# Mask tiles turned by ScalarE, loop turns beside an output product, output products one by one

### What is the reference?

```python
# x: 4096 x 512, adj: 4096 x 4096 of 0 and 1, 8 heads of 64
h = relu(layernorm(x));  x = x + gnn_attention(h, adj, W, a_dst)      # layer 0
h = relu(layernorm(x))                                               # layer 1:
keys, queries, values = (einsum('nj,hjk->hnk', h, W) for W in (Wks, Wqs, Wvs))
atts = einsum('hqk,hmk->hqm', queries, keys) / 8
atts = softmax(atts - 1e16 * (1 - adj), axis=-1)
x = x + einsum('hqm,hmk,hko->qo', atts, values, Wo)
```

### Which lines change?

ScalarE turns the OWN mask tiles, one tile four steps ahead of its first use, in place of VectorE, which did up to three in a row. The loops of TensorE, ScalarE, VectorE and GpSimd now end at the ring place of a block's first output product and not at the block's end. Output products come after steps 20, 22, 26 and 28 in place of two after 20 and two after 27. OWN tile 21 becomes 17, since OWN steps have to be second in their group of two.

```diff
-OWN = (5, 9, 11, 15, 19, 21, 25, 29, 31)
+OWN = (5, 9, 11, 15, 17, 19, 25, 29, 31)
...
-        FLIP = (0, 2, 9, 17)
+        LEAD = 4
...
-        after = {20: (0, 1), 27: (2, 3)}
+        after = {20: 0, 22: 1, 26: 2, 28: 3}
...
+        TURN = ring.index(("output", 0)) // TOGETHER * TOGETHER
...
         # GpSimd
-            with pool.Fori(0, NB) as qb:
...
+            turn = sum(1 for kt in SHARED if 0 < kt <= ring[TURN][1])
+            sums(0, 0, PAIRS * POOL_ADDS)
+            sums(1, 0, turn)
+            with pool.Fori(1, NB - 1) as qb:
+                sums(qb, turn, PAIRS * POOL_ADDS)
+                sums(qb + 1, 0, turn)
+            sums(NB - 1, turn, PAIRS * POOL_ADDS)
...
         # ScalarE
+            def flip(qb, kt):
+
+                act.wait_ge(mask_in[kt // KC], 16 * (qb + 1))
+                nc.scalar.activation(mask[:, :, kt, :], mask[:, :, kt, :], ACT.Copy, bias=float(EDGE_BYTE), scale=-1.0).then_inc(flipped, 1)
...
+                    if k + LEAD in OWN:
+                        flip(qb, k + LEAD)
...
-            exps(0, True)
-            with act.Fori(1, NB) as qb:
-                exps(qb, False)
+            exps(0, True, range(len(ring)))
+            exps(1, False, range(TURN))
+            with act.Fori(1, NB - 1) as qb:
+                exps(qb, False, range(TURN, len(ring)))
+                exps(qb + 1, False, range(TURN))
+            exps(NB - 1, False, range(TURN, len(ring)))
...
         # VectorE
-            def flip(qb, c):
-
-                dve.wait_ge(mask_in[c], 16 * (qb + 1))
-                for kt in OWN:
-                    if kt // KC == c:
-                        words = mask_words[:, :, kt, :]
-                        nc.vector.tensor_scalar(words, words, -1.0, 257.0 * EDGE_BYTE, ALU.mult, ALU.add).then_inc(flipped, 1)
...
-                    if k in FLIP:
-                        flip(qb, FLIP.index(k))
+                    if r == 0 and kt % KC == 0:
+                        dve.wait_ge(mask_in[kt // KC], 16 * (qb + 1))
...
         # VectorE's and TensorE's loops are cut at TURN in the same way as ScalarE's
```

More of the change, by code:

```diff
@@ L136, in graph_layers @@
         mask_float = part(wide, 64 * KB, 16 * KB, FP8).rearrange("p (t k n) -> p t k n", t=TB, k=NT)
-        mask_words = part(wide, 64 * KB, 16 * KB, mybir.dt.uint16).rearrange("p (t k n) -> p t k n", t=TB, k=NT)
         pool_sum = part(work, 16 * KB, 4 * KB, F32).rearrange("p (h n) -> p h n", h=2)
@@ L251, in graph_layers @@
             ring.append(("scores", k))
-            for r in after.get(k, ()):
-                ring.append(("output", r))
+            if k in after:
+                ring.append(("output", after[k]))
         TOGETHER = 2
         assert len(ring) % SB == 0 and len(ring) % TOGETHER == 0
+        assert all(at % TOGETHER == 1 for at, (kind, k) in enumerate(ring) if kind == "scores" and k % NT in OWN)
+        TURN = ring.index(("output", 0)) // TOGETHER * TOGETHER
         def projected(g, idx, s):
@@ L500, in _, with sums @@
             pool.sem_inc(pool_added, POOL_ADDS)
-            with pool.Fori(0, NB) as qb:
-                for r in range(PAIRS):
+            def sums(qb, begin, end):
+                for at in range(begin, end):
+                    r, n = at // POOL_ADDS, at % POOL_ADDS + 1
                     pair = PAIRS * qb + r
[L504 to L513, removed]
+                    k = r * NT + SHARED[n]
+                    pool.wait_ge(p_masked, STEPS * (qb + 1) + k + 1)
+                    if n == 1:
+                        pool.wait_ge(sums_joined, pair + 1)
+                        nc.gpsimd.tensor_tensor(pool_sum, prob[:, (shared_place(k) - 1) % PB, :, :],
+                                                prob[:, shared_place(k) % PB, :, :], ALU.add).then_inc(pool_added, 1)
+                    else:
+                        pool.wait_ge(pool_added, POOL_ADDS * (pair + 1) + n - 1)
+                        nc.gpsimd.tensor_tensor(pool_sum, pool_sum, prob[:, shared_place(k) % PB, :, :], ALU.add).then_inc(pool_added, 1)
+            turn = sum(1 for kt in SHARED if 0 < kt <= ring[TURN][1])
[5 more added lines that the diff above has]
+            sums(NB - 1, turn, PAIRS * POOL_ADDS)
         @block.scalar
@@ L671, in attention_high, with exps @@
                 nc.scalar.copy(ot_pair[:, r, 0, :], bank[7]).then_inc(ot_high, 1)
-            def exps(qb, first):
-                for at, (kind, k) in enumerate(ring):
+            def flip(qb, kt):
+                act.wait_ge(mask_in[kt // KC], 16 * (qb + 1))
+                nc.scalar.activation(mask[:, :, kt, :], mask[:, :, kt, :], ACT.Copy, bias=float(EDGE_BYTE), scale=-1.0).then_inc(flipped, 1)
+            def exps(qb, first, places):
+                for at in places:
+                    kind, k = ring[at]
                     if kind == "output":
                         continue
+                    if k + LEAD in OWN:
+                        flip(qb, k + LEAD)
                     act.wait_ge(s_ready, STEPS * (qb + 1) + k + 1)
@@ L1036, in add_x1, with masks @@
                                                op0=ALU.mult, op1=ALU.add).then_inc(out_ready, 1)
-            def masks(qb, first):
-                for at, (kind, k) in enumerate(ring):
+            def masks(qb, first, places):
+                for at in places:
+                    kind, k = ring[at]
                     if kind == "output":
@@ L1068, in masks @@
                             attention_low(*done)
-            masks(0, True)
-            with dve.Fori(1, NB) as qb:
-                masks(qb, False)
+            masks(0, True, range(len(ring)))
+            masks(1, False, range(TURN))
+            with dve.Fori(1, NB - 1) as qb:
+                masks(qb, False, range(TURN, len(ring)))
+                masks(qb + 1, False, range(TURN))
+            masks(NB - 1, False, range(TURN, len(ring)))
             join(NB - 1, PAIRS - 1)
@@ L1330, in gather, with attention @@
                     denominators(of - 1, PAIRS - 1)
-            def attention(qb, first):
-                for at in range(0, len(ring), TOGETHER):
+            def attention(qb, first, places):
+                for at in places:
                     for a in range(at, at + TOGETHER):
@@ L1341, in attention @@
                         gather(qb, first, a)
-            attention(0, True)
-            with pe.Fori(1, NB) as qb:
-                attention(qb, False)
+            attention(0, True, range(0, len(ring), TOGETHER))
+            attention(1, False, range(0, TURN, TOGETHER))
+            with pe.Fori(1, NB - 1) as qb:
+                attention(qb, False, range(TURN, len(ring), TOGETHER))
+                attention(qb + 1, False, range(0, TURN, TOGETHER))
+            attention(NB - 1, False, range(TURN, len(ring), TOGETHER))
             for at in range(-TOGETHER, 0):
```

### Where does the old version spend its time?

The page is one execution under the profiler, slowest core; times in us unless marked ns, Lnnn a source line. Parts: engine busy times, 40 slices in busy tenths (PEclk is TensorE's granted clock), DMA queues, the critical chain, the costliest instruction groups (busy, mean ns, idle before and its releaser), DMA issues.

```text
span 3003.7 us, 51825 instructions
## 1 busy us (share of the span) xinstructions
PE 2870.0 (96%) x17728; PEld 1091.0 (36%) x17728; DVE 1965.9 (65%) x2226; ACT 1826.4 (61%) x1728; POOL 1745.9 (58%) x796
## 2 busy tenths in 40 slices
PE   7879999998999799999999999999999999999998
PEld 3435555554444223333323323323323332332332
DVE  7883333332444477877777777786777776787776
ACT  3442222222222478768868867886876885887785
POOL 0200000000222488879879978887987996898786
PEclk9989999998999999999999999999999999999999
DMA  7236665652001100100100010010010001001000
GB/s 213 84 124 207 192 196 188 197 168 78 32 36 38 50 4 8 39 26 5 44 26 5 19 40 15 12 33 25 8 40 26 5 26 40 8 12 38 23 1 22
DMA packets 95145, 176.64 MB, mean 59 GB/s; under 512 B 27728, under 2 KB 44112, under 8 KB 93904
## 3 DMA queue, kind: packets, MB, share of 16 engines
q1 hardware_dynamic: 94928, 173.83, 17.9%
HBM read 127.14 MB, written 46.66 MB: 58 GB/s over the span
## 4 chain that ended last, share of the span: by engine, by line
PE 83%; DVE 6%; issue 5%; POOL 2%; ACT 2%; DMA 1%; SPq 0%; DVEq 0%; ACTq 0%; POOLq 0%
PE bank L1292 27%; PE score L1256 21%; PE score L1141 14%; PE score L1220 6%; PE score L1270 5%; PE score L1208 3%; PE score L1276 3%; POOL work L513 2%; DVE work L1056 2%; ACT score L685 1%; PE score L1112 1%; PE score L1126 1%; PE bank L1126 1%; PE bank L1301 1%; DVE nodes L845 1%
## 5 line engine op out<-in xcount | busy, mean ns | idle before, releaser
L513 POOL TENSOR_TENSOR work<-work 128x1024 f32<-128x1024 f32 x672 | 1583.7, 2357 | 191.5 <-DVE work L1056 144.7
L685 ACT ACTIVATE score<-score,small 128x1024 f32<-128x1024 f32 x1024 | 1186.0, 1174 | 322.5 <-PE score L1256 301.9
L1056 DVE TENSOR_TENSOR work<-score,wide 128x1024 f32<-128x1024 f32 x736 | 883.7, 1220 | 156.9 <-ACT score L685 126.3
L1256 PE MATMUL score<-wide 64*128 64x512 f16 x6144 | 760.1, 378 | 52.7 <-DVE work L1056 45.3
L1292 PE MATMUL bank<-work,nodes 128*64 128x512 f32 x2944 | 736.7, 604 | 11.1 <-DVE work L1056 10.9
L1256 PEld LDWEIGHTS score<-wide 64*128 64x128 f16 x6144 | 254.5, 94 | 718.2 <-issue 232.7
L495 POOL TENSOR_TENSOR wide<-wide 128x512 bf16 (+1 forms) x64 | 66.4, 1038 | 769.4 <-issue 575.9
L1141 PE MATMUL score<-wide,work 128*128 128x512 f16 x2048 | 486.8, 378 | 13.6 <-DVE wide L849 13.6
L1006 DVE SCALAR_TENSOR_TENSOR work<-score,work 128x1024 f32<-128x1024 f32 x256 | 313.2, 1223 | 218.6 <-ACT score L685 218.6
L684 ACT ACTIVATE wide<-score,small 128x1024 f32<-128x1024 f32 x288 | 346.7, 1204 | 102.1 <-PE score L1270 80.3
L1292 PE MATMUL bank<-wide,nodes 128*64 128x512 f32 x1152 | 296.1, 593 | 0.0
(11 more groups left out here) (114 smaller groups left out, 1789.4 us busy)
## 6 DMA issues: line engine op xcount, KB each, us to landing
work<-in_adj_dram SPq DMA_DIRECT2D x128, 512.0 KB, 4.4
adjt_dram<-work SPq DMA_DIRECT2D x32, 512.0 KB, 5.2
wide<-adjt_dram SPq DMA_DIRECT2D x32, 512.0 KB, 3.5
nodes<-in_x_dram SPq DMA_DIRECT2D x8, 1024.0 KB, 12.7
work<-in_x_dram SPq DMA_DIRECT2D x32, 256.0 KB, 3.9
x_dram<-nodes SPq DMA_DIRECT2D x32, 256.0 KB, 4.1
q_dram<-wide SPq DMA_DIRECT2D x32, 256.0 KB, 2.0
wide<-q_dram SPq DMA_DIRECT2D x32, 256.0 KB, 2.6
```

The costliest lines, as they stand in the source:

```text
L513: nc.gpsimd.tensor_tensor(pool_sum, pool_sum, prob[:, shared_place(k) % PB, :, :], ALU.add).then_inc(pool_added, 1)
L685: nc.scalar.activation(sc, sc, ACT.Exp, bias=neg_shift, scale=alpha).then_inc(s_exp, 1)
L1056: nc.vector.tensor_tensor(prob[:, place % PB, :, :].rearrange("p h (t n) -> p h t n", t=TB), score[at % SB][:, :, :].rearrange("p h (t n) ...
L1256: last = nc.tensor.matmul(score[buf][:, e, :], keys[rows, ks, r, kt * P:(kt + 1) * P], qs[r][rows, s, :], start=n == 0, stop=n == 2 and kt ...
```

### What were the times without the change?

| what | before |
|---|---|
| time, median of 3 runs | 3008.54 us (3006.86 to 3011.27) |
| time of the profiled execution | 3005.51 us |
| its span in the profile | 3003.7 us |
| PE (TensorE matmul) busy | 2870.0 us, 96% |
| DVE (VectorE) busy | 1965.9 us, 65% |
| ACT (ScalarE) busy | 1826.4 us, 61% |
| POOL (GpSimd) busy | 1745.9 us, 58% |
| PE's share of the chain that ended last | 83% |
| mean granted TensorE clock | 0.986 |

### What was predicted before the run?

TensorE sets the attention's pace (83% of the chain of waits); 37 us of mask waits less 5 to 8 us kept gives 30, less 7 to 10 us for ScalarE nets about 20: 2988 us, range 2974 to 3003.

### Faster or slower?

The edit saved 1.1% of the run time.

The kernel after takes 2974.24 us (median of 4 runs, 2973.41 to 2974.73) against 3007.7 us of the kernel before beside it; the ratio is 0.9887, 95% interval 0.987 to 0.9904. It is 1.13% faster, some 34 us, at the very low edge of the range that was given.

A forecast was written before the change was run, and what follows sets the result against it.

The forecast's parts named there:

- the bunch of 2.64 us: VectorE, at a block's start: turns three mask tiles in one go of 2.64 us; PE waits 2.51 us behind them.
- 37 us of waits for masks: TensorE in attention: 28.7 us before score products plus 8.3 us before value products; most should go.
- ScalarE falls about 1 us behind in each block, 7 to 10 us in all: ScalarE in attention: turning tiles and the attention copy put it about 1 us behind per block, costing 7 to 10 us.
- 20 us of 30: Whole attention: 30 us to gain from masks and turns, about 20 us net after ScalarE's lag.
- one group's sum, 3.5 us: ScalarE, two steps with one own tile: 2 x 1.17 + 1.20 = 3.5 us, close to PE's pace of some 3.7 us.
- flips of 0.59 us: ScalarE: a turned tile costs about 0.59 us, like its 128x512 copy; nine make 5.3 us in a block's first pair.
- The strongest way to the other side: Own tiles 15, 17, 19: ScalarE lags another 1 us in all 32 pairs, ending near 3020 us; slower by over 0.2%: 0.08.
- TensorE's own loop turn: PE's own turn and the start of a pair, where the joined sum is needed, keep some 5 to 8 us.
- The loop turn: ScalarE's and VectorE's turns move beside the first output product's 12 PE matmuls; with the flips, 30 us to gain.
- The output products: Attention: set one by one they starve ScalarE less, but PE hardly waits there, so counted as nothing.

### Why was the prediction right in direction and too small in size?

**The main cause.** The kernel got faster because VectorE no longer turns mask tiles in bunches of three. Moving the flips to ScalarE alone, with loops and output products left as they were, gave 2974.13 us, a ratio of 0.9887 to before; the whole change gave 2974.24 us and the same 0.9887. Putting the bunches back in the changed kernel cost 21 us (2995.12 us). A bunch of three held up a mask product by 2.6 to 3.05 us, and TensorE, which has three score slots and is busy 96% of the time, waited 2.51 us for it at a block's start and 1.38 us near the first output product. Behind three of the seven waits of 2.51 us the granted clock also fell to 0.50 for some 3 us; with the flips moved alone these falls went too, and TensorE's busy time in the attention fell by 5.6 us.

**Why the bunch was dear.** It is not its work. A flip takes 0.22 us where GpSimd is idle; one that began beside a GpSimd addition of 2.39 us ended with it after 2.37 us. With the bunch set one step earlier, while GpSimd waited for the join, its three tiles took 0.49 us in place of 2.64 us, and the kernel took 2999.04 us, about 10 us less. The Trainium skill, page "SBUF — State Buffer", section "SBUF: two separate sides", says that VectorE and GpSimd share one pair of ports as an exclusive lock, which the one that comes second waits for through the whole instruction, and that a VectorE instruction in a two-port mode needs it; by that rule a flip that begins just behind an addition lasts about as long as the addition, and the trace agrees, with 2.37 us beside the addition and 0.22 us away from it. That this flip runs in such a mode no run here shows by itself. Bunching was the second half of the fault: turned one by one on VectorE a flip still took up to 1.56 us, but the slack of its step took it up, and the kernel took 2977.22 us. The attention was then as long as with the flips on ScalarE (1931.4 and 1931.3 us in the profiled executions), so the gain came from taking the bunches apart and hardly from the other engine.

**What the prediction had right.** It found the bunch of 2.64 us and the 2.51 us behind it, and said that most of 37 us of waits for masks would go. They went, and more: counted over all the attention, waits for VectorE fell from 60.3 to 12.7 us. The 37 us were read from 1300 us on and left out 10.6 us in the first two blocks.

**The step that failed.** "ScalarE falls about 1 us behind in each block, 7 to 10 us in all" was taken off the gain, which left 20 us of 30. It was worked out from one group's sum, 3.5 us against TensorE's pace of 3.7 us, with flips of 0.59 us on top. The flips took 0.62 us, so their size was right, and ScalarE does come near its limit: in the first 35 us of a block it is busy 32.2 us. But TensorE was busy 35.0 of the same 35 us, so it waited for nobody, and its waits name ScalarE in no trace. The same flips on VectorE, one by one, left the attention just as long (1931.4 us beside 1931.3). So the term measured 0 us when the flips were moved alone. In the whole change two waits, of 0.76 and 0.86 us at two of the five loop turns, may hang on it, as the mask products that TensorE waits for there come themselves behind ScalarE. Without the term the forecast would have been about 2978 us. The strongest way to the other side, ScalarE falling behind at own tiles 15, 17 and 19 in all pairs, did not come: TensorE does not wait for it in any pair.

That the rest of the sum then comes near 34 us is in part luck. Two further errors worked against each other: the waits left out in the first two blocks and the falls of the clock made the gain larger than was counted, and TensorE's own loop turn, counted within 5 to 8 us, took 14.8 us of idle time and brought falls of the clock of its own.

**The loop turn.** The prediction counted it as a gain beside the output product and left 5 to 8 us for TensorE's own turn and the joins. In the kernel as measured, the turn lost: with all loops turned at the block's end again it took 2964.66 us, about 10 us less. TensorE stood 2.5 to 3.1 us after the first two matmuls behind each turn, and behind four of the five the granted clock then fell from 1.00 to 0.50, so that the output product behind took 3.7 to 4.5 us and not 2.76. With 128 idle instructions at the start of TensorE's program, which shift where the loop's head lies, the stalls and these falls were gone and the same kernel took 2963.1 us. The idle instructions themselves delayed TensorE's first matmul from 13.2 to 23.9 us, so the 11 us won are some 20 us less in the attention and some 10 us more ahead of it. By the whole time this kernel is hardly to be told from the one that turns at the block's end (2963.1 and 2964.66 us); in the attention of the profiled executions it is 12 us shorter (1910.5 and 1922.8 us). So the idea of turning beside the output product holds where the stall is away, by one trace each. The Trainium skill, page "Runtime: NRT & Kernel Launch", section "Instruction fetch mechanics", says that instructions come in blocks of 256 and that a taken branch out of the blocks at hand stalls until its target's block is fetched; a head just ahead of a block's end would then run a few instructions and stand again for the next block. The two matmuls and the 2.55 us behind them fit that, and the shift by half a block took them away; where the head lies within a block was not measured, so this cause is argued and not shown.

**The output products.** They were counted as nothing. With the stall shifted away, the old order took 2967.56 us and the new one 2963.1 us, a few microseconds (3.0 us within the attention), by waits of 0.30 and 0.67 us a block in the trace. Moving own tile 21 to 17 was never run alone and may have brought some microseconds too.

So the balance: the flips brought 34 us. The turn, the output products and own tile 17 together brought nothing in the kernel as measured: with the stall gone they take a further 20 us out of the attention, and as the loop's head lies, the stall and the slow clock behind it eat all of that.

### What carries over to other kernels?

A short VectorE instruction beside a GpSimd stream can last as long as GpSimd's instruction: read its least and greatest duration, not its mean, and set such instructions one at a time, several steps ahead of their use, or where GpSimd waits. When a long loop turns on the engine that bounds the kernel, look at the rows just behind the turn; if it stands with nothing to wait for, shift the loop's head with idle instructions before the plan of the loop is judged. Count what the idle instructions cost: 128 of them at the start of TensorE's program put its first matmul off by 10.7 us here, half of what the shift won. And read a term of waits over the whole stage, not from some way into its second block. A term for an engine that falls behind by a microsecond has to be set against its idle time in the same stretch before it is subtracted.

### What did the runs show of the hardware?

- VectorE's 128x256 uint16 flip took 0.21 to 2.37 us for the same work, as GpSimd was idle or in an addition of some 2.36 us; ScalarE's flip of the same tile, 128x512 bytes, took 0.62 to 0.64 us, beside the same additions too.
- TensorE's loop turn cost 2.8 to 3.7 us of idle time at one place of the loop's head and 0.2 to 0.75 us after a shift of 128 instructions, with the same work around it. With the 128 semaphore increments that made the shift TensorE's first matmul started 10.7 us later.
- Idle stretches of 2.5 to 3.1 us on a busy TensorE were followed by a fall of the granted clock to 0.50 in some cases and not in others. It fell behind three of seven mask waits of 2.51 us in the kernel before and behind four of five stalls at the loop turn in the kernel after, and came back some 3 us later. With the old order of output products it fell behind all five stalls of the profiled execution, for some 7 us each; that kernel took 2973.3 to 2974.1 us in two runs and 2984.6 to 2985.7 us in two others. What decides between them stays open.
